# Spreading Q, K and V of a 16-head attention: transfers into cleared buffers, masked ScalarE operations, and 32x32 logit tiles

### What is the reference?

```python
x = x + L0_xattn(layernorm(x), ctx)      # one head, 257 keys
x = x + L0_attn(layernorm(x))            # linear attention: causal, 16 heads, elu+1, 32 tokens
x = x + L0_ffn(layernorm(x))             # 8 experts, top 2
x = x + L1_xattn(layernorm(x), ctx)      # best key per token is gathered; 16 heads share its k and v of 8 channels
x = x + L1_attn(layernorm(x))            # causal softmax attention, 16 heads, rotary positions, 32 tokens
x = x + L1_ffn(...)                      # 8 experts, top 1, with capacity, and a residual MLP

# softmax attention, per batch and head (L1_attn)
scores = einsum('bhqd,bhkd->bhqk', q, k) * 8 ** -0.5
attn = softmax(where(causal, -inf, scores)); out = einsum('bhqk,bhkd->bhqd', attn, v)
# linear attention (L0_attn): out = (sum over k<=q of (q'.k') v) / (sum over k<=q of q'.k' + 1e-6)
```

### What does the change do?

QX, KX and VX get another layout and are filled otherwise. GpSimd sets QX and KX to zero once, at the end of the first cross attention. In every turn transfers on SP's queue then copy only the parts that aren't zero: 4 transfers of 32 partitions for Q (linear attention only), 16 of 8 partitions for K. V, now with a column of ones, is spread by 4 ScalarE activations with a mask as scale, in place of GpSimd's multiplication. In both softmax attentions QX is no longer used: the logits come from qT itself in tiles of 32 rows and 32 columns, 16 products a tile of tokens in place of 4, and the scale moves into the exponential. The cross attention copies K from PSUM first (kT). The linear attention's logits are 32 columns wide, 16 products in place of 4. All hardware loops are written out.

```diff
-        QX = shared("QX", [P, 2, TPG * BPT, Q4, SEQ])
-        KX = shared("KX", [P, 2, TPG * BPT, H4, SEQ])
-        VX = shared("VX", [P, 2, TPG * BPT, Q4, VW])
+        QX = shared("QX", [P, 2, Q4, GT])
+        KX = shared("KX", [P, 2, H4, GT])
+        VX = shared("VX", [P, 2, H4, TPG * BPT, Q4, HW])
...
-            with eng.Fori(0, (GROUPS - 4) // 2) as i:
+            for i in range(0, (GROUPS - 4) // 2):
...
-                    for b in range(BPT):
-                        mm = nc.tensor.matmul(out_[:, b * P:(b + 1) * P], batch_of(QX[:, s], t, b), batch_of(KX[:, s], t, b),
-                                              start=not self.causal, stop=True, skip_group_check=True)
...
+                for b in range(BPT):
+                    at = (t * BPT + b) * SEQ
+                    for q in range(4):
+                        now = slice(q * SEQ, (q + 1) * SEQ)
+                        if self.softmax:
+
+                            if self.causal and b == 0:
+                                nc.tensor.matmul(out_[now, :], spread16[now, :],
+                                                 maskneg16[now, :].unsqueeze(1).to_broadcast([SEQ, HEADS, SEQ]),
+                                                 start=True, stop=True, skip_group_check=True)
+                            mm = nc.tensor.matmul(out_[now, b * P:(b + 1) * P], qT[now, s, at:at + SEQ],
+                                                  KX[now, s, :, at:at + SEQ],
+                                                  start=not self.causal, stop=True, skip_group_check=True)
+                        else:
+                            mm = nc.tensor.matmul(out_[now, b * P:(b + 1) * P], KX[:, s, q, at:at + SEQ],
+                                                  QX[:, s, :, at:at + SEQ], start=True, stop=True)
...
-        def spread_values(eng, s, done):
-            eng.tensor_tensor(VX[:, s, :, :, 0:QW].rearrange("p b q (h d) -> p (b q) h d", d=DH),
...
+        def sp_spread_queries(sp, s, source, done):
+
+            for q in range(Q4):
+                sp.dma_start(QX[q * QW:(q + 1) * QW, s, q, :], source[q * QW:(q + 1) * QW, :]).then_inc(done, 16)
+
+        def sp_spread_keys(sp, s, source, done):
+
+            for h in range(H4):
+                for q in range(Q4):
+                    at = q * QW + h * DH
+                    sp.dma_start(KX[at:at + DH, s, h, :], source[at:at + DH, :]).then_inc(done, 16)
+
+        def act_spread_values(s, h, done):
+            nc.scalar.activation(VX[:, s, h, :, :, :].rearrange("p b q w -> p (b q w)"),
+                                 V[:, :, :, :].rearrange("p b q w -> p (b q w)"),
+                                 ACT.Copy, scale=C("headcol")[:, h:h + 1]).then_inc(done, 1)
...
+                        def clear(g):
+                            for s in range(2):
+                                nc.gpsimd.memset(QX[:, s, :, :], 0.0)
+                                nc.gpsimd.memset(KX[:, s, :, :], 0.0)
...
+                        def spread_k(g, s):
+                            att.logits_made(sp, g)
+                            sp.wait_ge(k_copied, g + 1)
+                            sp_spread_keys(sp, s, kT, KX_ready)
...
-                            for h in range(H4):
-                                act_spread_keys(s, bank[2], h, KX_ready)
+                            act.wait_ge(KX_ready, KX_DONE * g)
+                            nc.scalar.copy(kT[:, :], bank[2][:, :]).then_inc(k_copied, 1)
```

More of the change, by code:

```diff
@@ L38 @@
 QW = H4 * DH
-VW = QW + H4
+HW = DH + 1
+VW = H4 * HW
 E0, F0 = 8, 256
@@ L55 @@
 CONST, CONST_W = columns([
-    ("ident", 128), ("headcol", 4), ("minushalf", 4),
-    ("quarter4", 4), ("quarter4scaled", 4), ("head4", 4), ("causal", 32),
-    ("cos", 32), ("sin", 32), ("maskneg", 32), ("spread", 128), ("before", 128), ("ones", 128),
+    ("ident", 128), ("headcol", 4), ("minushalf", 4), ("causal", 32),
+    ("cos", 32), ("sin", 32), ("maskneg", 32), ("spread", 32), ("before", 128), ("ones", 128),
     ("keybase", 32), ("rank8", 8), ("expertbase", 8), ("tokenid", 32), ("restart", 256)])
@@ L66 @@
     ("g_nw", 128), ("g_nb", 128), ("g_nwcol", 1), ("g_nbcol", 1), ("g_w", 10), ("g_rb1", 4), ("g_rb2", 128), ("g_b1", 32)])
-CONST_FIRST = CONST["quarter4"][0]
+CONST_FIRST = CONST["causal"][0]
 SMALL_FIRST = SMALL["a_w"][0]
@@ L209, in shared @@
             return attention_buffers.enter_context(nc.sbuf_tensor(name, shape, dt))
-        QX = shared("QX", [P, 2, TPG * BPT, Q4, SEQ])
-        KX = shared("KX", [P, 2, TPG * BPT, H4, SEQ])
-        VX = shared("VX", [P, 2, TPG * BPT, Q4, VW])
-        V = shared("V", [P, TPG * BPT, Q4, DH])
-        qT = shared("qT", [P, GT])
+        QX = shared("QX", [P, 2, Q4, GT])
+        KX = shared("KX", [P, 2, H4, GT])
+        VX = shared("VX", [P, 2, H4, TPG * BPT, Q4, HW])
+        V = shared("V", [P, TPG * BPT, Q4, HW])
+        VM = shared("VM", [P, 2, TPG * BPT, H4, HW])
+        qT = shared("qT", [P, 2, GT])
         kT = shared("kT", [P, GT])
@@ L310, in pe_logits, with logits_made @@
                 pe.wait_ge(self.logits_used[k], 2 * g + t // 2)
[L311 to L316, removed]
-                    for b in range(BPT):
-                        mm = nc.tensor.matmul(out_[:, b * P:(b + 1) * P], batch_of(QX[:, s], t, b), batch_of(KX[:, s], t, b),
-                                              start=not self.causal, stop=True, skip_group_check=True)
[L320 to L324, removed]
+                for b in range(BPT):
[13 more added lines that the diff above has]
+                                                  QX[:, s, :, at:at + SEQ], start=True, stop=True)
                 mm.then_inc(self.logits_ready[k], 1)
+            def logits_made(self, eng, g):
+                if not is_first(g):
+                    eng.wait_ge(self.logits_ready[1], 2 * g - 2)
             def dve_weigh(self, dve, steps, g, t):
@@ L398, in dve_normalise @@
                 if self.softmax:
[L399 removed]
+                    steps.did(nc.vector.reciprocal(rsum, pv[:, :, :, DH]))
                 else:
[L401 removed]
+                    steps.did(nc.vector.tensor_scalar(rsum, pv[:, :, :, DH], eps16, None, ALU.add))
                     steps.settle()
@@ L514, in _ @@
                                 load(0)
-                        with sp.Fori(1, GROUPS) as g:
+                        for g in range(1, GROUPS):
                             for t in range(TPG):
@@ L758, in front @@
                                                     ALU.add).then_inc(bias_added, 1)
+                        def clear(g):
+                            for s in range(2):
+                                nc.gpsimd.memset(QX[:, s, :, :], 0.0)
+                                nc.gpsimd.memset(KX[:, s, :, :], 0.0)
                         pool.wait_ge(loaded, 32)
                         front(0)
-                        turns(pool, lambda g: front(1), lambda g, s, more, ahead: front(g + 2) if ahead else None, lambda g: None)
+                        turns(pool, lambda g: front(1), lambda g, s, more, ahead: front(g + 2) if ahead else None, clear)
         def linear_attention():
@@ L783, in linear_attention, with _, front @@
                 with nc.Block() as block:
+                    @block.sync
+                    def _(sp):
+                        def front(g, s=0):
+                            if not is_first(g):
+                                sp.wait_ge(att.OT_ready, g - 1)
+                            sp.wait_ge(qT_ready, g + 1)
+                            sp_spread_queries(sp, s, qT[:, 0, :], QX_ready)
+                            sp.wait_ge(kT_ready, g + 1)
+                            sp_spread_keys(sp, s, kT, KX_ready)
+                        turns(sp, front, lambda g, s, more, ahead: front(g + 1, 1 - s) if more else None, lambda g: None)
                     @block.tensor
@@ L806, in turn @@
                         def turn(g, s, more, ahead):
-                            pe.wait_ge(QX_ready, Q4 * g + Q4)
-                            pe.wait_ge(KX_ready, H4 * g + H4)
+                            pe.wait_ge(QX_ready, QX_DONE * g + QX_DONE)
+                            pe.wait_ge(KX_ready, KX_DONE * g + KX_DONE)
                             att.pe_logits(pe, g, s, 0)
@@ L859, in front_3, with spread_v, front @@
                             nc.scalar.activation(spare2[:, :], spare2[:, :], ACT.Exp).then_inc(exp_ready, 1)
-                        def front_4(g, s):
-                            act.wait_ge(qT_ready, g + 1)
+                        def spread_v(g, s):
+                            act.wait_ge(v_copied, g + 1)
                             if not is_first(g):
                                 act.wait_ge(att.OT_ready, g - 1)
-                            for q in range(Q4):
-                                act_spread_queries(s, q, "quarter4", QX_ready)
-                            act.wait_ge(kT_ready, g + 1)
                             for h in range(H4):
```

(139 more changed lines are left out.)

108 lines of the change are left out of this document (31 added, 77 removed).

### Where does the old version spend its time?

The page is one execution under the profiler, slowest core; times in us unless marked ns, Lnnn a source line. Parts: engine busy times, 40 slices in busy tenths (PEclk is TensorE's granted clock), DMA queues, the critical chain, the costliest instruction groups (busy, mean ns, idle before and its releaser), DMA issues. The chain is left out here.

```text
span 1256.8 us, 30139 instructions
## 1 busy us (share of the span) xinstructions
PE 925.1 (74%) x11588; PEld 650.3 (52%) x11588; DVE 650.1 (52%) x2091; ACT 484.4 (39%) x846; POOL 316.1 (25%) x317
## 2 busy tenths in 40 slices
PE   5998667774999999995777876787688588108920
PEld 2554446664677777772545554455456366005620
DVE  3444257775566666643666754666765564510012
ACT  2443155542544444432445452544434233103400
POOL 2110043332111111102222210422321454360045
PEclk9889678877999999995899887888888699558965
DMA  6787500003000000002332410000000100013323
GB/s 241 278 284 267 205 3 2 0 2 113 24 1 1 1 0 1 1 1 77 121 110 76 126 36 18 2 2 1 0 2 3 51 0 1 21 46 101 109 69 90
DMA packets 37558, 78.09 MB, mean 62 GB/s; under 512 B 3912, under 2 KB 20936, under 8 KB 36936
## 3 DMA queue, kind: packets, MB, share of 16 engines
q1 hardware_dynamic: 33744, 68.28, 16.0%
q0 software_dynamic: 3712, 8.40, 2.4%
HBM read 68.27 MB, written 8.39 MB: 61 GB/s over the span
## 5 line engine op out<-in xcount | busy, mean ns | idle before, releaser
L193 POOL TENSOR_SCALAR variance<-moments 128x4 f32<-128x4 f32 x64 | 14.7, 230 | 567.7 <-DVE moments L172 567.0
L1095 PEld LDWEIGHTS bank<-ew,f_hidden 128*128 128x128 f32 x1024 | 124.1, 192 | 29.7 <-issue 29.7
L1153 ACT ACTIVATE f_hidden<-bank,small 128x512 f32<-128x512 f32 x128 | 87.4, 688 | 103.9 <-PE bank L1084 102.1
L1095 PE MATMUL bank<-ew,f_hidden 128*128 128x128 f32 x1024 | 124.3, 275 | 0.0
L1084 PE MATMUL bank<-f_zT,ew 128*128 128x512 f32 x256 | 123.7, 607 | 0.0
L1254 DVE SCALAR_TENSOR_TENSOR X<-bank,f_share,X 128x128 f32<-128x128 f32 (+1 forms) x256 | 72.0, 344 | 95.2 <-PE bank L1095 95.2
L184 DVE TENSOR_SCALAR Z<-X,moments,rstd 128x128 f32 (+1 forms) x160 | 82.8, 580 | 30.6 <-POOL rstd L195 30.5
L318 PE MATMUL bank<-KX,QX 128*128 128x128 f32 x512 | 81.9, 308 | 0.7 <-issue 0.5
L417 PE MATMUL bank<-const,Z 128*128 128x128 f32 x128 | 29.8, 377 | 68.0 <-DVE Z L184 67.7
L318 PEld LDWEIGHTS bank<-KX,QX 128*128 128x128 f32 x512 | 69.2, 210 | 16.4 <-issue 15.5
L436 ACT ACTIVATE QX<-qT,const 128x512 f32<-128x512 f32 x96 | 64.4, 715 | 17.0 <-POOL qT L1814 8.6
(11 more groups left out here) (213 smaller groups left out, 1839.5 us busy)
## 6 DMA issues: line engine op xcount, KB each, us to landing
keysT<-ctxT_dram SPq DMA_DIRECT2D x64, 514.0 KB, 6.1
c_keysN<-ctxN_dram SPq DMA_DIRECT2D x32, 512.0 KB, 6.0
f_w<-g_w_dram SPq DMA_DIRECT2D x16, 256.0 KB, 3.6
ew<-f_w_dram SPq DMA_DIRECT2D x2, 1024.0 KB, 11.4
rowspace_dram<-zeros SPq DMA_DIRECT2D x1, 2048.0 KB, 9.7
f_places<-rowspace_dram SPq DMA_DIRECT2D x8, 256.0 KB, 3.2
results_dram<-f_result POOLq DMA_DIRECT2D x8, 256.0 KB, 3.9
out_dram<-X SPq DMA_DIRECT2D x8, 256.0 KB
```

The lines of the kernel that those rows point to most:

```text
L1095: mm = nc.tensor.matmul(bank[6 + k][:, t * D:(t + 1) * D], hidden[:, e % 4, f, t * P:(t + 1) * P], ew2[:, at:at + D], start=(f == 0), stop ...
L1153: nc.scalar.activation(hidden[:, e % 4, f, :], bank[2 + 2 * (e % 2) + f][:, :], ACT.Gelu, bias=W("f_b1")[:, 2 * e + f:2 * e + f + 1]).then ...
```

### How long did it take before?

| | |
|---|---|
| device time, median of 3 | 1244.52 us (1243.4 to 1254.24) |
| span of the profiled execution, first to last instruction | 1256.8 us |
| busy: PE, PEld | 925.1 us (74%), 650.3 us (52%) |
| busy: DVE, ACT, POOL | 650.1 us (52%), 484.4 us (39%), 316.1 us (25%) |
| mean granted clock of TensorE | 0.851 |

### Faster or slower?

The kernel now needs 14.3% more time.

The changed kernel took 1425.67 us (median; 1416.45 to 1428.97) against 1243.96 us of the kernel before: ratio 1.143, 95% interval 1.138 to 1.148, so some 180 us slower. The profiled execution has a time of 1416.45 us and a span of 1414.7 us.

The account below looks back on a forecast made before the run. Each group's first logits, waiting for spread Q and K, were taken to hold TensorE's turn. Second cross +36, linear +10, rotary -17, loops -3 sum to +26 us on 1244.5: 1270 us, range 1228 to 1320.

Parts of the forecast that it names:

- The mechanism: All three attentions: spreading Q and K lies on the path to a group's first logits whenever it ends after work beside it.
- the issue of one transfer: Spreading of Q and K by transfers: issues on one queue were taken to follow each other every 0.38 us.
- the landing: End of each transfer series: smallest full load seen landing 2.5 us after issue; 2.3 us put into the estimate.
- The stage was to grow by 36 us: Second cross attention: K's spreading 8.6 us in place of 2.4; eight turns each 5 to 6 us longer, less about 1.
- The credit of 1 us a turn for a freed ScalarE: Second cross attention: about 1 us taken off each turn's growth because ScalarE no longer spreads K.
- a credit: Linear attention: some 3 us a turn back without GpSimd's spreading of V, against 4.4 us; net +1.3 us a turn, +10 us.
- the 9.5 us expected: Linear attention: twenty transfers for Q and K, about 19 x 0.38 + 2.3 us, against two times 2.57 us on ScalarE.
- the sign: Rotary attention: 8 us of transfers nearly fit before K is needed; of 3.4 us, 2.2 us a turn saved: -17 us.
- V on ScalarE: Linear attention: four VectorE normalisations take 1.11 us instead of 4.48 us without GpSimd's spreading of V; some 3 us come back.
- The small tiles: Logits from 32x32 tiles: taken as equal in time if four tiles run side by side.
- small tiles that run one after another: Rival case for the logits: time above 1320 us; no chance of its own given.
- the 3 us that the prediction took off for them: Whole kernel: hardware loops written out, -3 us.

### Why was the prediction wrong?

**The main cause.** The changed kernel took 1425.67 us against 1243.96 us because the spreading of Q and K by 20 or 16 small transfers, issued one after another on one queue, stands between K and the first logits of every turn. With this spreading alone put back on ScalarE, the changed kernel took 1199.77 us: the transfers cost some 226 us, and the rest of the change saves 3.7% (interval 2.9 to 4.4%). The series of issues is the cost and not the bytes: with one transfer of the same bytes for each of Q and K the kernel took 1209.75 us, and in the second cross attention sixteen issues alone fill 10.66 us of a turn.

**The mechanism was named rightly, its size was not.** The prediction was 1270 us, with 1228 to 1320 us as its range, and the transfers on the path as the reason for a slower kernel. The term that was mis-sized is the issue of one transfer: 0.38 us from one issue to the next, read from the start of the kernel, where whole-width loads and a one-partition load from main memory follow each other. A copy of 8 partitions inside the on-chip memory took 0.625 us to issue in the median, 0.67 us from one to the next. In the second cross attention that makes 0.6 + 15 x 0.67 + 2.05 = 12.7 us from K's copy to logits in place of 8.6 us; the landing (estimated 2.3 us, from the last issue's start to the logits 2.05 us) was right. The stage was to grow by 36 us, 4.5 us a turn, and grew by 94 us, 11.8 us a turn (94.1 / 8). The longer way to the logits makes 10.1 us of that (12.7 in place of 2.65 us). The other 1.7 us a turn the prediction did not have; they fit TensorE's clock, though no run separates them: the granted clock in the stage fell from 0.85 to 0.73 of full speed and TensorE's busy time rose from 151.0 to 169.9 us; the logits after a 10 us wait took 1.93 us at a granted clock of 0.50, later ones of the same turn 1.08 us at 1.00. The credit of 1 us a turn for a freed ScalarE did not show either: with K on ScalarE again and Q's copies still left out, ScalarE was busy 75.3 in place of 94.8 us and the stage took 209.3 us against 208.6 us before.

The Trainium skill, in "DMA: Bandwidth & Descriptors", section "Issuing engines are not separate DMA queues", says that the time to initiate a transfer "is usually small relative to the DMA itself". Here it was not: sixteen issues took 10.7 us and the last landing 1.4 us behind the end of its issue.

**In the linear attention a credit was counted that could not be earned.** The prediction set 3 us a turn, from a VectorE no longer slowed by GpSimd, against 4.4 us of longer spreading, and arrived at +10 us. The stage grew by 64 us. Twenty transfers took 15.0 us from the end of Q's computation to logits in place of the 9.5 us expected (5.1 us in a turn with Q and K on ScalarE). And the normalisation, at 1.1 us in place of over 4 us, was ready 9 us before the logits began: a shorter wait beside a longer one does not shorten the turn. Such terms are not summed, the later one counts.

**In the rotary attention the sign was wrong.** The transfers were to fit into the 11 us before K is needed, and the stage to shrink by 17 us. They took 12 us from K's completion to the mask, the turn beside them had become shorter (TensorE was done with the work ahead of the mask 9 us after K was complete), and TensorE waited 36 us in all ahead of the mask: the stage grew by 14 us. With ScalarE's spreading of K in their place it took 184.3 us against 206.7 us before, so a gain of 22 us was there where the prediction had set 17 us, and the transfers took it away.

**V on ScalarE was judged rightly.** The prediction gave some 3 us a turn for taking V's multiplication off GpSimd, where the normalisation lies on the path. With Q and K on ScalarE, putting V back on GpSimd cost 50 us in all (1249.77 against 1199.77 us), 24.3 us (3.0 us a turn) in the linear and 20.9 us (2.6 us a turn) in the rotary attention; four normalisations took 4.84 us beside GpSimd's operation and 1.13 us without. By the Trainium skill, "SBUF — State Buffer", section "Who interferes with whom", VectorE and GpSimd share a port pair; when VectorE runs in one of its two-port modes, the instruction that issues first holds the pair to its end, and tensor_scalar is among the operations that can enter such a mode. The trace agrees in that the normalisation ends only after GpSimd's 4.03 us. That these normalisations ran in such a mode, and that the shared port makes the delay and not something else that comes with GpSimd's operation, no run here shows.

**The small tiles were judged rightly, and the loops are no cause.** The time came out above 1320 us, which the prediction had kept for small tiles that run one after another; they do not. In the kernel before, eight logit instructions on the full array took 1.16 us:

```profile
645.33 1.16 PE L318 MATMUL bank<-KX,QX 128*128 128x128 f32 x8
```

Thirty-two on 32x32 tiles took 1.08 us in the changed kernel. One of the eight takes 275 ns by itself, so they follow each other every 0.13 us; at that pace thirty-two would take 4.2 us (an estimate from these numbers). They took a quarter of it, so the four tiles run side by side. Loops written out in the kernel before gave 1243.14 against 1250.27 us, ratio 0.997 (0.993 to 1.001): the 3 us that the prediction took off for them are too few to be told from none.

**What stays open.** In the profiled executions the first cross attention took 156.2 us before and 139 to 147 us in all other kernels. The kernel with loops alone written out has 141.5 us there, but its whole time cannot be told from that of the kernel before, so one execution of the kernel before cannot settle whether the loops or the state of the loads made that. Nor did any run divide the issues between two queues, or find why a copy of 8 partitions takes longer to issue than a wide one.

### What carries over to other kernels?

Price a series of transfers by the number of its issues on one queue times an issue of that very shape, plus one landing, and set it against the room that the turn has; saved engine time does not pay for it where the engine was not what the turn waited for. If data must be spread on the path, one engine's four operations of 0.6 us beat sixteen transfers, and a single transfer of the same bytes came within 1% of them in the whole time. Where two savings lie under the same wait, take the larger end time, not the sum.

### What did the runs show of the hardware?

Among copies inside the on-chip memory, those of fewer partitions took longer to issue: 0.47 us in the median for 128 partitions and 256 KB, 0.59 us for 32 partitions and 64 KB, 0.625 us for 8 partitions and 16 KB. Loads from main memory took less, whether large or small: 0.33 us for 128 partitions and 514 KB (in the second cross attention), 0.29 us for one partition and 8 KB. So size alone does not set it; what does was not tried. Four diagonal 32x32 tiles that write different partitions of one PSUM bank ran side by side: thirty-two instructions in 1.08 us against eight on the full array in 1.16 us.
